# VectorE's instruction order in a two-layer LoRA kernel: evictions of the first two products and the split of B1

**Profile.** The page is one execution under the profiler, slowest core; times in us unless marked ns, Lnnn a source line. Parts: engine busy times, 40 slices in busy tenths (PEclk is TensorE's granted clock), DMA queues, the critical chain, the costliest instruction groups (busy, mean ns, idle before and its releaser), DMA issues.

```text
span 2074.7 us, 27867 instructions
## 1 busy us (share of the span) xinstructions
PE 2054.9 (99%) x9374; PEld 1707.7 (82%) x9374; DVE 1588.9 (77%) x2188; ACT 726.5 (35%) x1294; POOL 726.3 (35%) x517
## 2 busy tenths in 40 slices
PE   7999999999999999999999999999999999999999
PEld 6888888888888888888888888888888888888887
DVE  6688968877888787778778677767677887777785
ACT  6562323333233333333333333333333333333332
POOL 2145314550405452213444121545040455131453
PEclk9999999999999999999999999999999999999999
DMA  9886658995747895747896655798564789574776
GB/s 362 255 286 213 213 143 271 291 290 158 240 112 238 247 310 171 215 121 213 245 317 193 193 165 156 236 296 267 156 205 136 214 275 313 147 218 121 218 220 192
DMA packets 284665, 458.02 MB, mean 221 GB/s; under 512 B 27244, under 2 KB 90732, under 8 KB 284012
## 3 DMA queue, kind: packets, MB, share of 16 engines
q1 hardware_dynamic: 216808, 331.97, 51.8%
q10 hardware_dynamic: 67428, 122.19, 19.6%
q0 software_dynamic: 288, 2.10, 0.2%
HBM read 382.75 MB, written 74.45 MB: 220 GB/s over the span
## 4 chain that ended last, share of the span: by engine, by line
PE 88%; DVE 3%; DMA 1%; issue 1%; SPq 0%; ACT 0%; POOL 0%; DVEq 0%; ACTq 0%; POOLq 0%
PE acc L1679 27%; PE acc L1685 27%; PE acc L1690 27%; PE h_acc L1587 2%; PE h_acc L1591 2%; PE acc L1601 1%; DMA w_raw<-wc_t 1%; DVE w_lo L1148 1%; PE h_acc L1590 1%; DVE xop_lo L1174 0%; DVE x_sum L1163 0%; DVE vp_lo L1143 0%; DVE c_acc L1256 0%; DMA x_pre<-w_t 0%; DVE c_out L1326 0%
## 5 line engine op out<-in xcount | busy, mean ns | idle before, releaser
L937 POOL TENSOR_TENSOR w_raw<-w_raw,w_second 128x512 f32<-128x512 f32 x464 | 660.3, 1425 | 1213.7 <-DMA w_second<-wc_t 668.8
L1148 DVE TENSOR_TENSOR w_lo<-w_raw,w_hi 128x512 fp32r<-128x512 f32 x672 | 573.3, 856 | 420.3 <-ACT w_hi L974 418.2
L974 ACT ACTIVATE w_hi<-w_raw 128x512 fp32r<-128x512 f32 x672 | 424.3, 632 | 1226.6 <-PE acc L1690 1009.8
L1679 PE MATMUL acc<-xop_hi,w_hi 128*128 128x512 f32 x2688 | 725.5, 391 | 4.8 <-DVE c_pre L1326 2.1
L1685 PE MATMUL acc<-xop_lo,w_hi 128*128 128x512 f32 x2688 | 723.3, 390 | 0.0
L1690 PE MATMUL acc<-xop_hi,w_lo 128*128 128x512 f32 x2688 | 722.3, 390 | 0.0
L1679 PEld LDWEIGHTS acc<-xop_hi,w_hi 128*128 128x128 f32 x2688 | 502.5, 188 | 109.5 <-ACT w_hi L974 6.1
L1690 PEld LDWEIGHTS acc<-xop_hi,w_lo 128*128 128x128 f32 x2688 | 504.0, 188 | 104.2
L1685 PEld LDWEIGHTS acc<-xop_lo,w_hi 128*128 128x128 f32 x2688 | 504.0, 188 | 103.5
L1174 DVE TENSOR_TENSOR xop_lo<-x_sum,xop_hi 128x512 fp32r<-128x512 f32 x240 | 158.6, 681 | 3.8 <-ACT xop_hi L990 3.0
L1326 DVE TENSOR_TENSOR c_out<-acc,c_out 128x512 f32<-128x512 f32 x224 | 149.8, 680 | 4.4 <-PE acc L1601 3.8
(11 more groups left out here) (117 smaller groups left out, 1000.7 us busy)
## 6 DMA issues: line engine op xcount, KB each, us to landing
w_raw<-wc_t SPq DMA_DIRECT2D x448, 256.0 KB, 3.9
w_second<-wc_t ACTq DMA_DIRECT2D x320, 256.0 KB, 4.4
w_raw<-v_t SPq DMA_DIRECT2D x208, 256.0 KB, 4.4
w_second<-v_t ACTq DMA_DIRECT2D x144, 256.0 KB, 4.9
x_in<-x_t SPq DMA_DIRECT2D x128, 256.0 KB, 5.8
out_t<-c_out SPq DMA_DIRECT2D x128, 256.0 KB, 5.3
w_part<-w_t SPq DMA_DIRECT2D x32, 512.0 KB, 8.0
v_t<-v_part SPq DMA_DIRECT2D x32, 512.0 KB, 8.3
```

The costliest lines, as they stand in the source:

```text
L937: nc.gpsimd.tensor_tensor(w_raw[:, r, :], w_raw[:, r, :], w_second[:, n % RAW2, :], ALU.add if sign > 0 else ALU.subtract).then_inc(w_summ ...
L974: nc.scalar.activation(flat(w_hi[:, s % RING, :, :]), w_raw[:, r, :], ACT.Copy).then_inc(w_hi_ready, 1)
L1148: nc.vector.tensor_tensor(flat(w_lo[:, s % RING, :, :]), w_raw[:, s % RAW, :], f(flat(w_hi[:, s % RING, :, :])), ALU.subtract).then_inc(w_ ...
L1679: nc.tensor.matmul(bank[:, :], w_hi[:, s % RING, kk, :], xop_hi[:, place, :], start=(k == 0), stop=False)
```

**Timings so far.**

| what | value |
|---|---|
| time, median of 3 (lowest, highest) | 2074.81 us (2074.73, 2075.91) |
| the profiled execution's own time | 2076.39 us |
| its span in the profile | 2074.7 us |
| TensorE busy | 2054.9 us, 99% |
| VectorE busy | 1588.9 us, 77% |
| ScalarE busy | 726.5 us, 35% |
| GpSimd busy | 726.3 us, 35% |
| chain of waits that ended last | TensorE 88%, VectorE 3%, DMA 1%, issue 1% |

**Computes.**

```python
def layer(x, ids, W, b, A, B, scale):          # W: 2048 x 2048
    h = einsum('bsd,brd->bsr', x, A[ids])
    return x @ W.T + b + scale * einsum('bsr,bor->bso', h, B[ids])
x = x + layer(x, itok_B_6_15, W0, b0, A0, B0, 1)
x = x + layer(x, itok_B_0_23, W1, b1, A1, B1, 2)
```

**Change tried.** Only VectorE's list of slots changes, in three places; no instruction is added or dropped. The split of B1's low half (`b1_lo`) in slot 4 goes from ahead of the five operations that make E and its mask to behind them. The evictions of M5's tiles 6 and 7 go to the very head of their slots, ahead of the weight's low part. The evictions of M3 in product 1 go from near the end of their slots to right behind the weight's low part, ahead of `a_add` and all other work of the slot; M5's tiles 2 to 5 now also stand ahead of `a_add`. Products 2 and later keep their place.

```diff
             for g in range(NG + 4):
                 q, j = divmod(g, STEPS)
                 pl, i = divmod(q, NPROD)
+                for qq, m in evictions(g):
+                    if qq == M5 and m >= MH - 2:
+                        evict(qq, m)
                 if g + 2 < NG:
                     w_split_lo(g + 2)
                 if g == 0:
                     for k in range(KS, KH):
                         x_split_lo(0, k)
+                for qq, m in evictions(g):
+                    if qq == M5 and 2 <= m < MH - 2 or qq == M3:
+                        evict(qq, m)
                 if (v := a_unit_at(g)) is not None:
                     a_add(v)
-                for qq, m in evictions(g):
-                    if qq == M5 and m >= 2:
-                        evict(qq, m)
                 for n in parts_split(g) if g > 1 else []:
                     split_part_lo(n)
...
                 if g == 4:
                     a_split_lo(0)
-                    dve.wait_ge(b1_hi_ready, 1)
-                    nc.vector.tensor_tensor(b1_lo[:, :], b1_rows[:, :], f(b1_hi[:, :]),
-                                            ALU.subtract).then_inc(b1_lo_ready, 1)
                     dve.wait_ge(t_filled, E_USE + 1)
...
                     nc.vector.tensor_tensor(e_bd[:, :], e_bd[:, :], mask[:, :], ALU.mult).then_inc(e_masked, 1)
+                    dve.wait_ge(b1_hi_ready, 1)
+                    nc.vector.tensor_tensor(b1_lo[:, :], b1_rows[:, :], f(b1_hi[:, :]),
+                                            ALU.subtract).then_inc(b1_lo_ready, 1)
...
                 for qq, m in evictions(g):
-                    if qq != M5 or m < 2:
+                    if qq == M5 and m < 2 or qq > M3:
                         evict(qq, m)
```

**Effect.** The edit hardly moved the run time (+0.14%).

The changed kernel takes 2078.19 us (median of 19 executions, 2076.22 to 2080.86) where the kernel before takes 2074.81 us (median of 19 beside them, 2073.12 to 2078.19). The ratio is 1.0014 with a 95% interval of 1.0008 to 1.0020: slower by 0.14%, about 3 us. That is inside the band of 0.2%, but it is not nothing, and it is on the other side of the forecast of 2074.3 us (2073.0 to 2075.8).

What follows compares the result with a forecast made beforehand. TensorE, busy 99% of the span, was taken as the bound; its three eviction waits total 3.3 us. The terms summed to 0 to 1.5 us gained, likeliest 0.5: 2074.3 us, with 8 chances in 10 for 2073.0 to 2075.8.

Steps and rivals of the forecast that it cites:

- The step that failed: Eviction at 153.48 us, one weight split late: put ahead of it, it ends about 0.6 us sooner and TensorE gains 0.6 us.
- sum of slot 24: At 192.08 us the eviction passes the 1.21 us sum at L1181; later sum and split cost 0.3 us, not gain 0.9.
- these two places: The moved evictions at 192.08 and 215.35 us: VectorE is busy without a break there, so its total work stays unchanged.
- E ahead of B1: B1's 2.29 us go behind E; E reaches ScalarE 2.2 us sooner, but TensorE's next eviction follows both: no gain.
- The third wait: At 215.35 us the eviction passes 1.29 us of splits and stops holding the step; some 0.5 of 1.26 us are left.
- The rival that the forecast named: Later sum delays ScalarE's next second-weight load by 1.2 us, VectorE waits as much longer, the third wait grows: 2076 us.

**Why the forecast came out on the wrong side.**

In what follows a weight's low part is what VectorE subtracts for a step's last four matmuls, its high part what ScalarE rounds for the first eight, and `x_pre` the blocks of the second weight that SyncE loads for the second product. "From step 15" counts from the start of step 15 in the trace in question.

The main cause of the slowdown, as far as the runs tell the parts of the change from each other, is the two evictions of the first product that were moved to the very head of slots 15 and 16. Done alone in the kernel before, that move took the time from 2074.40 to 2077.15 us (ratio 1.0017, 1.0008 to 1.0025), as much as the whole change (1.0014). Put back alone in the changed kernel, it left 2075.62 us beside 2074.48 (1.0006, 0.9997 to 1.0015). What is left there, 1.1 us, is not clear of nothing and not excluded either, and the trace of that kernel still shows a loss of the second product's moved evictions.

**The step that failed.** The forecast said that at 153.48 us the eviction stands one weight split late, and that ahead of the split "it ends about 0.6 us sooner, and TensorE gains 0.6 us". It put at nothing what waits for the operations that the eviction now passes. The eviction ended only 0.16 us sooner (9.60 against 9.76 us from step 15). TensorE's 1.18 us wait went away because TensorE itself came later: it had waited 1.03 us ahead of step 16 for `vp_lo`, which stands behind the moved eviction of slot 15. Step 17 began 0.17 us sooner, not 0.6. And the low part of step 18 came 1.6 us later (10.2 against 8.6 us). TensorE did not need it for some time, but SyncE did, which may load the next weight only when that low part has read its buffer, and which issues in order: the weight load and the first four loads of `x_pre` behind it went out 1.6 us later. VectorE, which waits for `x_pre` two slots on, started on it at 21.5 to 22.5 us in the five traces with that move and the loads in their old place, and at 19.5 to 20.4 us in the three without it.

With the move alone that lateness was carried on: the low part of step 23 started at 36.1 us where it was 33.6, and TensorE waited 5.14 us for the evictions of the second product instead of 2.14 us.

**Two ways to the loss.** In the profiled execution of the changed kernel the lateness of `x_pre` was not carried on: the low part behind it took 0.68 us instead of 1.77, and VectorE stood level with the kernel before at 33.60 us. There the 2.46 us wait came from the second product's moved evictions: the low parts of steps 24 and 25 took 1.78 and 1.77 us instead of 0.68 each, and the sum of slot 24 stood behind two evictions. With the first product's evictions put back the sum came just as late (47.12 against 47.05 us; 44.69 before). In the execution with filler matmuls, whose order on VectorE is the changed one, the lateness of `x_pre` was carried on (34.80 us). So the changed kernel has both ways, and what each is worth in its median stays open.

Leaving VectorE's order as changed and issuing those loads ahead of the weight load brought the time back to 2074.48 us, level with before (1.0000, 0.9991 to 1.0009). This fits the way through SyncE's queue but does not show it alone: the early loads brought VectorE to `x_pre` at 19.2 us, 1.1 us sooner than in the kernel before, and in the kernel before they gave 2073.42 against 2074.40 us (0.9994, 0.9985 to 1.0003). How much of the 1.2 to 2.0 us by which `x_pre` came later is the later issue, and how much slower landing, is not settled: the last of the eight loads was issued only 0.4 us later, but the slowest took 6.9 us to land in the changed kernel and 7.7 us with the move alone, against 6.1 us before.

**"VectorE is busy without a break around these two places, so its order moves, not its sum."** This failed for the second product: the sum depends on the order. A low part that started while one of GpSimd's additions was running took 1.44 to 1.78 us in the second product; one that started together with an addition kept 0.68 us, and the addition then took 1.83 or 1.84 us instead of 1.74 (before, the low parts of steps 24 and 25). Evictions, with one input in PSUM, kept to 0.68 us throughout. In the same way `vp_lo` took 2.32 instead of 1.22 us once GpSimd's addition started ahead of it and not behind it. Whoever moves an eviction also moves GpSimd, which adds the residual to the evicted tile, and so which of the two engines is held up.

The Trainium skill, page "SBUF — State Buffer", section "Who interferes with whom", says that a VectorE instruction with two SBUF inputs contends with a GpSimd instruction that reads SBUF, and one with at most one SBUF input, outside the modes that take both ports, does not; the trace agrees.

**The sum of slot 24.** The forecast said that the sum would end 1.2 us later, ScalarE's split wait for it, and step 27's high part stand behind the split: a loss of 0.3 us instead of a gain of 0.9. The mechanism was right and the size was too small. TensorE waited 2.46 us at step 27 in the profiled execution, because VectorE reached slot 24 1.16 us late as well and the sum came 2.4 us later. With the sum put back alone the wait was 1.25 us and the kernel took 2076.12 us, beside 2074.93 for the kernel before. Made late alone in the kernel before, the sum gave 2076.42 against 2074.93 us (1.0006, 0.9997 to 1.0015), so by itself it is not shown to cost anything.

**The clock was not in the forecast.** After the idle 2.46 us the granted clock fell to its lower level and step 27 took 4.46 instead of 2.80 us, 1.7 us more. With ten matmuls put into the wait the clock stayed at its upper level and the step took 2.72 us; that kernel's median was 2077.54 us (1.0011 of before, 1.0002 to 1.0020), so in the median the clock's part is not resolved. The fall seems to be the rule in the changed kernel: the mean granted clock was 0.998 or 0.999 in all 19 of its executions; it reached 1.000 in 6 of 11 with the wait filled and in 27 of 77 of the kernel before. That mean also counts falls elsewhere in the run.

The Trainium skill, page "TensorE: Matmul & The Clock Gate", section "What's actually happening", says that the clock is gated by how busy the engine has lately been and has two levels, 1.2 and 2.4 GHz; the trace agrees, with the fall right behind the idle time and none where it was filled.

**What held, and what only looked so.** E ahead of B1 changed nothing that TensorE could see: step 5, which waits for the eviction behind both, started at 63.18 before and 63.77 us after, the same 0.59 us apart as steps 6 to 8. The third wait, at 215.35 us, disappeared as forecast, but not for the forecast's reason: its eviction ended only 0.3 us sooner (71.3 against 71.6 us from step 15), while TensorE, held up at step 27, came 3.2 us later and found it done. That step 35 was then 1.2 us less late than step 34 is part of an earlier loss taken back. The rival that the forecast named, a later sum that delays ScalarE's queue and makes the time 2076 us, had the right side and the late sum; its last step, a third wait that grows, did not come.

**What to carry to other kernels.**

Before an operation is put behind another, list all who wait for it, the queues that only wait to reuse its input buffer included: here the low part's customer that was served late was not the matmul but a weight load at the head of an in-order queue, with four loads right behind it that another engine needed two slots later. A wait that TensorE shows is the end of a chain: when it goes, look whether its releaser came sooner or TensorE came later. And where two engines hold each other up, a new order changes how long their instructions take. Here, issuing the loads ahead of the waiting one brought the changed kernel level with the kernel before.

**What the runs showed of the hardware that was not expected.**

A single idle stretch of 2.46 us, and one of 2.32 us in the kernel with the first product's evictions put back, amid a TensorE that was otherwise busy, was followed by the lower clock level; idle stretches of 1.69 and 1.25 us in other kernels were not. The length alone does not tell: at 25 us, in the prelude, an idle stretch of 2.27 us in the kernel before was followed by a granted clock of 0.50 (25 to 28 us), and one of 3.18 us in the kernel with the first product's move alone by 1.00. Of VectorE's `vp_lo` and the GpSimd addition beside it, the one that started later took longer: 1.22 and 2.20 us with `vp_lo` first, 2.32 and 1.67 us with the addition first. The time of one and the same kernel (the kernel before) scattered from 2072.31 to 2078.51 us over its executions, so that one profiled execution of each kernel could not have ranked changes of 3 us.
